# Relation aggregation with its mixing block spread over two rounds, four sum banks and bucket numbers read a group ahead

## The chip, the cores and the metric

The kernel runs on one core of one Trainium2 chip. The metric is the device time of one execution in microseconds (us). The median of three runs of the kernel before is 4787.1 us (4783.79 to 4789.54).

## The reference, cut to what matters

The network has two layers on a graph of 3125 nodes with 256 features and 53125 directed edges. The part that the change touches belongs to the second layer. For each of six relation types, rows of `transformed` are gathered by source node and summed by destination node; next to it, and independent of it, a linear-attention block with a small MLP works on the nodes.

```python
# relation aggregation: 53125 edges, 6 types
transformed = einsum('ni,rio->rno', x, W) + b[:, None, :]
agg = zeros((6, 3125, 256)).at[edge_types, dst].add(transformed[edge_types, src])
# mixing block (attention state kv and k-sum are already folded into `fold` and `kb`)
q   = elu(x_norm @ Wq) + 1
msg = layer_norm(((q / (q @ ksum + 1e-6)) @ kv) @ Wm) * g1 + b1
h   = relu(concat(x_norm, msg) @ W1)
out = x_in + x_norm + layer_norm(h @ W2) * g2 + b2
```

## The kernel before, in words

Edges have been sorted by bucket, which is a block of 125 destination nodes and a relation (25 x 6 = 150 buckets), and each bucket is padded to whole tiles of 128 edges. There are 576 tile places. Counting the edges in the inputs by bucket fills 454 of them; the other 122 hold index 0 in every row, so each of their 128 row reads goes to row 0 of `transformed`. `tb_c` holds the bucket number of each tile.

`aggregate_and_mix` does two jobs in one pass: 24 rounds of 12 groups of 2 tiles. Node block t+1 of the mixing block is worked on during round t.

- **GpSimd (POOL)** issues one indirect DMA per tile into one of NG group buffers of `gath`; it waits on `used` before it fills a buffer again.
- **TensorE (PE)**, function `sums`, waits for the gather (`gathered`), the one-hot matrix (`hot_ready`) and a free sum bank (`added`), and multiplies the gathered rows with the one-hot matrix into `prod`. A tile takes two products, which are four matmul records in the trace, so a group is 8 records.
- **VectorE (DVE)**, function `add_group`, reads the two bucket numbers of the group from `tb_c` into registers (`tile_numbers`, line 478 in the trace), waits on `used`, and per tile adds `prod` to the accumulator `sT` at the address that the number gives (line 1768) and makes the one-hot matrix of a later group (line 1759). It waits on `summed` after each tile and then frees the bank with `added`.
- **The mixing block** is cut into pieces that stand between the groups, in the same place of each engine's program. On TensorE: `pq` (group 0), `pd` (2), `po` (4), `pt` (6), `hid` (8), `py` (10). On VectorE: lower part of the ELU (0), `q1` and `base` (1), the division `rr` (2), statistics of `po` (4), `ma` (5), statistics of `py` (10), `y` (11). On ScalarE: exponential, two square roots, `mT`, `hr`.
- **SyncE (SP)** fetches a 125 KB block of turned rows (`xTt`) and one of own rows (`xt`) and stores `y`, once a round.

All queues are in order. A piece of the mixing block that waits holds up every group behind it on its engine. Rounds are a hardware loop (`Fori`), so the wait values and the addresses of `tb_c` and `tab` are computed in registers.

Of the kernel before, what the change touches and what calls it, by code (L numbers as in the profile page):

```python
# [1667 lines left out]
def aggregate_and_mix(nc, ph, cn, so, source, acc, w, kept, x_d, xT_d, out_d):  # L1668

    G, NG, GR = 2, 4, 12  # L1670
# [4 lines left out]
    prod = [ph.ps(f"prod{s}", [128, G, 2 * P]) for s in range(2)]  # L1675
    gathered, hot_ready, used = ([ph.sem(f"{n}{g}") for g in range(NG)] for n in ("gathered", "hot_ready", "used"))
    added, summed = [ph.sem(f"added{s}") for s in range(2)], ph.sem("summed")
# [4 lines left out]
    xt, xTt = ph.sb("xt", [P, D]), ph.sb("xTt", [128, KC, P])  # L1682
    low, q1, rr = ph.sb("low", [128, 2, P]), ph.sb("q1", [128, 2, P]), ph.sb("rr", [128, 2, P])
    base, ma, mT, hr, y = ph.sb("base", [P, D]), ph.sb("ma", [P, D]), ph.sb("mT", [128, KC, P]), ph.sb("hr", [128, 4, P]), ph.sb("y", [P, D])
    st, mv, ve, sd, rs = (ph.sb(n, [P, 2, c]) for n, c in (("st", 6), ("mv", 2), ("ve", 1), ("sd", 1), ("rs", 1)))
    pq, pd, po = ph.ps("pq", [128, 2, P]), ph.ps("pd", [128, 2, P]), ph.ps("po", [P, 512])
    pt, hid, py = ph.ps("pt", [128, KC, P]), ph.ps("hid", [128, 4, P]), ph.ps("py", [P, 512])
    x_in, xT_in, stored = ph.sem("x_in"), ph.sem("xT_in"), ph.sem("stored")
    q_made, lowered, exped, q_ready, d_made, qn_ready, o_made = (
        ph.sem(n) for n in ("q_made", "lowered", "exped", "q_ready", "d_made", "qn_ready", "o_made"))  # L1690
    var_ready, rooted, ma_ready, turned, mT_ready, h_made, relued, y_made, y_ready, based, steps = (
        ph.sem(n) for n in ("var_ready", "rooted", "ma_ready", "turned", "mT_ready", "h_made", "relued", "y_made", "y_ready",
                            "based", "steps"))
    CH = 11
# [4 lines left out]
    with nc.Block() as block:  # L1699
# [9 lines left out]
        @block.sync  # L1709
        def _(sp):  # L1710
            def fetch(t):
                sp.wait_ge(h_made, t + 1)
                sp.dma_start(xTt[:, :, :], xT_d[:, bass.ds(t, 1), :, :].rearrange("p a k f -> p (a k) f")).then_inc(xT_in, 16)
                sp.wait_ge(based, t + 1)
# [5 lines left out]
            sp.sem_inc(h_made, 1)  # L1720
            sp.sem_inc(based, 1)
            fetch(0)
            with sp.Fori(0, rounds) as r:
                fetch(r + 1)
                store(r)
            store(rounds)
            sp.wait_ge(stored, 16 * NT + 16)

        @block.scalar
        def _(act):  # L1730
            def mix(t, g):
                if g == 0:
                    act.wait_ge(lowered, t + 1)
                    nc.scalar.activation(low[:, :, :], low[:, :, :], ACT.Exp).then_inc(exped, 1)
                if g == 4 or g == 10:
                    i = g // 10
                    act.wait_ge(var_ready, t * 2 + i + 1)
                    nc.scalar.activation(sd[:, i, :], ve[:, i, :], ACT.Sqrt).then_inc(rooted, 1)
                if g == 6:
                    act.wait_ge(turned, t + 1)  # L1740
                    nc.scalar.activation(mT[:, :, :], pt[:, :, :], ACT.Copy).then_inc(mT_ready, 1)
                if g == 8:
                    act.wait_ge(h_made, t + 2)
                    for m in range(4):
                        ins = nc.scalar.activation(hr[:, m, :], hid[:, m, :], ACT.Relu, bias=w["hb"][:, m:m + 1])
                    ins.then_inc(relued, 1)
            for g in range(GR):
                mix(0, g)
            with act.Fori(0, rounds) as r:
                for g in range(GR):  # L1750
                    mix(r + 1, g)

        @block.vector
        def _(dve):
# [8 lines left out]
            def add_group(r, g, last):  # L1763
                numbers = tile_numbers(nc, "vector", so.tb, r * (GR * G) + g * G, G)
                dve.wait_ge(used[g % NG], r * (GR // NG) + (g // NG + 2))
                for j in range(G):
                    a = one(acc[:, bass.ds(numbers[j], 1), :])
                    nc.vector.tensor_tensor(a, a, prod[g % 2][:, j, :], ALU.add).then_inc(summed, 1)  # L1768
                    if g + 2 < GR:
                        one_hot(r, g + 2, j)  # L1770
                    elif not last:
                        one_hot(r + 1, g + 2 - GR, j)
# [3 lines left out]
            def stats(t, i, src, chain):  # L1776
# [3 lines left out]
                nc.vector.tensor_scalar(ve[:, i, :], mv[:, i, 1:2], EPS, None, ALU.add).then_inc(var_ready, 1)  # L1780

            def mix(t, g):

                if g == 0:
                    dve.wait_ge(q_made, t + 1)
                    nc.vector.tensor_scalar(low[:, :, :], pq[:, :, :], 0.0, None, ALU.min).then_inc(lowered, 1)
                if g == 1:
                    dve.wait_ge(exped, t + 1)
                    nc.vector.scalar_tensor_tensor(q1[:, :, :], pq[:, :, :], 0.0, low[:, :, :], ALU.max, ALU.add).then_inc(q_ready, 1)
                    dve.wait_ge(x_in, t * 16 + 16)  # L1790
                    dve.wait_ge(y_ready, t + 1)
                    nc.vector.tensor_scalar(base[:, :], xt[:, :], lift[:, bass.ds(t, 1)], drop[:, bass.ds(t, 1)],
                                            ALU.mult, ALU.add).then_inc(based, 1)
                if g == 2:
                    chain = Chain(dve, steps, t * CH)
                    dve.wait_ge(d_made, t + 1)
                    dve.wait_ge(q_ready, t + 2)
                    chain(nc.vector.tensor_scalar(rr[:, :, :], pd[:, :, :], 1e-6, None, ALU.add))
                    chain(nc.vector.reciprocal(rr[:, :, :], rr[:, :, :]))
                    nc.vector.tensor_tensor(rr[:, :, :], q1[:, :, :], rr[:, :, :], ALU.mult).then_inc(qn_ready, 1)  # L1800
                if g == 4:
                    dve.wait_ge(o_made, t + 1)
                    stats(t, 0, po[:, 0:D], Chain(dve, steps, t * CH + 2))
                if g == 5:
                    chain = Chain(dve, steps, t * CH + 4)
                    dve.wait_ge(rooted, t * 2 + 1)
                    chain(nc.vector.reciprocal(rs[:, 0, :], sd[:, 0, :]))
                    nc.vector.tensor_scalar(ma[:, :], po[:, 0:D], mv[:, 0, 0:1], rs[:, 0, :], ALU.subtract, ALU.mult).then_inc(ma_ready, 1)
                if g == 10:
                    dve.wait_ge(y_made, t + 1)  # L1810
                    stats(t, 1, py[:, 0:D], Chain(dve, steps, t * CH + 5))
                if g == 11:
                    chain = Chain(dve, steps, t * CH + 7)
                    dve.wait_ge(rooted, t * 2 + 2)
                    dve.wait_ge(stored, t * 16 + 16)
                    chain(nc.vector.reciprocal(rs[:, 1, :], sd[:, 1, :]))
                    chain(nc.vector.tensor_scalar(y[:, :], py[:, 0:D], mv[:, 1, 0:1], rs[:, 1, :], ALU.subtract, ALU.mult))
                    chain(nc.vector.tensor_tensor(y[:, :], y[:, :], w["g2"][:, :], ALU.mult))
                    chain(nc.vector.tensor_tensor(y[:, :], y[:, :], base[:, :], ALU.add))
                    nc.vector.tensor_tensor(y[:, :], y[:, :], w["b2"][:, :], ALU.add).then_inc(y_ready, 1)  # L1820
            for s in range(2):
                dve.sem_inc(added[s], 1)
            dve.sem_inc(stored, 16)
            for g in range(2):
                for j in range(G):
                    one_hot(0, g, j)
            for g in range(GR):
                mix(0, g)
# [881 lines left out]
```

## Time and profile before

| what | value |
|---|---|
| median of 3 runs | 4787.1 us |
| profiled execution, its own time | 4790.54 us |
| span of its trace | 4788.8 us |
| TensorE busy | 3315.9 us (69%) |
| VectorE busy | 2511.3 us (52%) |
| GpSimd busy | 2152.3 us (45%) |
| ScalarE busy | 920.5 us (19%) |
| mean granted TensorE clock | 0.804 |
| first gather of the stage to the last `y` | 2518.6 to 3465.6 us |

The program is a series of stages that are separated by barriers. Busy shares over the whole span mix stages with different limits; the stage in question is a fifth of the span, and its own rows are shown below. The difference between the profiled execution's time and its span (1.7 us) lies around the trace.

### The profile page before, as it was taken

To read this page: it belongs to the slowest core of one execution; us is meant where nothing else is said; L and a number is where in the kernel's file an instruction comes from. 1 tells how busy PE (TensorE), PEld (TensorE's weight loads), DVE (VectorE), ACT (ScalarE), POOL (GpSimd) and SP (SyncE) were. 2 spreads that over 40 slices of the span, in tenths; PEclk is the share of its full clock that TensorE was granted. 3 is DMA by queue.
4 is the path that set the end of the run, shared out by engine and by line. 5 is a ranking of instruction groups with operands and counts; after the bars stand their busy time and mean duration, and the time that the engine had idled before them with its cause. 6 is when DMAs were issued, how large, how long until landed. Compare 5 with 4: busy or idle time off the path is not lost. (4 is left out here: it accounts for less than half of the span.)

```text
span 4788.8 us, 70744 instructions
## 1 busy us (share of the span) xinstructions
PE 3315.9 (69%) x17840; PEld 2584.3 (54%) x17841; DVE 2511.3 (52%) x7717; ACT 920.5 (19%) x2171; POOL 2152.3 (45%) x2212
## 2 busy tenths in 40 slices
PE   1755627666438997672976777776699999457695
PEld 0543314444338886441445666666567777457684
DVE  4457938888618887566345656665523333222001
ACT  0300000000014552210111111111033333034342
POOL 2756757777567772454725666665400000000102
PEclk7977759888659998555987777777699999678897
DMA  1100013333402222002332333338700000230112
GB/s 54 24 6 4 2 45 100 101 106 105 96 3 37 43 42 54 21 2 107 106 102 84 93 94 95 95 93 84 75 8 5 5 5 5 88 123 5 44 32 70
DMA packets 198691, 271.22 MB, mean 57 GB/s; under 512 B 75437, under 2 KB 159517, under 8 KB 197107
## 3 DMA queue, kind: packets, MB, share of 16 engines
q0 software_dynamic: 91392, 145.04, 15.2%
q1 hardware_dynamic: 107111, 124.13, 8.2%
q8 instruction: 62, 1.02, 0.1%
q14 instruction: 126, 1.03, 0.1%
HBM read 203.13 MB, written 65.82 MB: 56 GB/s over the span
## 5 line engine op out<-in xcount | busy, mean ns | idle before, releaser
L1706 POOL DMA_INDIRECT r_gath<-transformed,tab_c x576 | 549.5, 954 | 392.9 <-PE r_prod L1847 252.7
L224 POOL DMA_INDIRECT table_wc<-wc_rec,wc_addr x416 | 410.1, 986 | 375.9 <-issue 124.3
L1847 PE MATMUL r_prod<-r_hot,r_gath 128*128 128x125 f32 x2304 | 416.4, 345 | 193.2 <-DVE r_hot L1759 142.7
L224 POOL DMA_INDIRECT table_ka<-ka_rec,ka_addr x416 | 405.8, 975 | 245.8 <-issue 125.2
L531 POOL DMA_INDIRECT ag_gath<-support,ka_tab x448 | 426.5, 952 | 178.1 <-issue 135.7
L1847 PEld LDWEIGHTS r_prod<-r_hot,r_gath 128*128 128x128 f32 x2304 | 382.2, 253 | 226.9 <-DVEq L1774 122.4
L2420 POOL DMA_INDIRECT by_expert<-f_nodes,f_pos x25 | 29.6, 1183 | 957.5 <-DVE f_pos L2395 950.2
L1768 DVE TENSOR_TENSOR r_sT<-r_sT,r_prod 128x250 f32 x576 | 239.5, 416 | 355.3 <-issue 168.8
L683 PE MATMUL ag_prod<-ag_gath,ag_hot 128*125 128x256 f32 x896 | 283.7, 472 | 188.8 <-DMA ag_gath<-support,ka_tab 185.5
L1234 DVE SCALAR_TENSOR_TENSOR bm_acc<-bm_pen,b_ge,bm_acc 128x125 bf16 x1152 | 325.3, 345 | 44.0 <-DVE bm_acc L1234 15.1
L683 PEld LDWEIGHTS ag_prod<-ag_gath,ag_hot 128*125 128x125 f32 x896 | 196.3, 229 | 265.8 <-DMA ag_gath<-support,ka_tab 226.5
L1185 POOL DMA_INDIRECT b_ge<-gat_rows,kb_tab x288 | 282.9, 982 | 91.7 <-issue 87.5
L1971 PE MATMUL r_pqk<-r_sc_T,r_w 128*128 128x375 f32 x800 | 264.8, 489 | 17.7 <-ACT r_sc_T L2040 17.6
L556 DVE TENSOR_TENSOR x<-x,ag_prod 125x256 f32 x448 | 188.3, 420 | 100.5 <-PE ag_prod L683 67.8
L1110 PE MATMUL bm_hid<-xT,bu_w 128*128 128x125 f32 x1600 | 197.7, 278 | 52.4 <-PEq L64 52.4
L1110 PEld LDWEIGHTS bm_hid<-xT,bu_w 128*128 128x128 f32 x1600 | 197.6, 195 | 57.9 <-issue 52.5
L156 ACT ACT_TABLE_LOAD x4 | 5.1, 1283 | 1136.5 <-PEq L64 1136.5
L1120 PE MATMUL bm_y<-bu_w,bm_hT 128*125 128x256 f32 x800 | 195.5, 388 | 34.5 <-DVE bm_ys L1139 34.2
L2252 PE MATMUL f_hid<-f_rT,f_w 128*128 128x128 f32 (+1 forms) x1824 | 218.0, 278 | 1.9 <-ACT f_rT L2278 1.9
L2252 PEld LDWEIGHTS f_hid<-f_rT,f_w 128*128 128x128 f32 x1824 | 213.4, 194 | 4.4 <-ACT f_rT L2278 2.8
L1971 PEld LDWEIGHTS r_pqk<-r_sc_T,r_w 128*128 128x128 f32 x800 | 152.3, 193 | 116.2 <-ACT r_sc_T L2040 17.8
L546 DVE TENSOR_SCALAR ag_hot<-ramp,ka_tab 128x125 f32<-128x125 f32 x448 | 163.3, 366 | 36.8 <-PEq L64 36.8
(547 smaller groups left out, 6328.4 us busy)
## 6 DMA issues: line engine op xcount, KB each, us to landing
transformed<-c_tr SPq DMA_DIRECT2D x75, 250.0 KB
expert_out<-bm_ys SPq DMA_DIRECT2D x100, 125.0 KB
r_gath<-transformed,tab_c POOLq DMA_INDIRECT x576, 2.8
f_wd<-in_L_ffn_Wd_dram SPq DMA_DIRECT2D x8, 1024.0 KB
ag_gath<-support,ka_tab POOLq DMA_INDIRECT x448
table_ka<-ka_rec,ka_addr POOLq DMA_INDIRECT x416
table_wc<-wc_rec,wc_addr POOLq DMA_INDIRECT x416, 3.3
e_y_head<-expert_out SPq DMA_DIRECT2D x1, 6500.0 KB
```

The costliest lines, as they stand in the source:

```text
L224: nc.gpsimd.indirect_dma_start(self.table, bass.IndirectOffsetOnAxis(ap=self.addr[:, c:c + 1], axis=0), self.rec[:, c, :], None).then_inc( ...
L531: nc.gpsimd.indirect_dma_start(gath[:, b, t % G, :], None, source, bass.IndirectOffsetOnAxis(ap=tab[:, t, 0:1], axis=0)).then_inc(gathered ...
L683: ins = nc.tensor.matmul(prod[k % 2][j // 2][0:P, j % 2, :], hot[:, g, j, :], gath[:, g, j, :], start=True, stop=True)
L1110: ins = self.nc.tensor.matmul(self.hid[n % 2][:, m, :], self.w1[:, e, k, m * 128:(m + 1) * 128], self.xT[:, k, t, :], start=(k == 0), stop ...
L1120: ins = self.nc.tensor.matmul(self.y[n % 2][:, 0:D], self.hT[:, n % 2, m, :], self.w2[:, n % N_EXP0, m, :], start=(m == 0), stop=(m == sel ...
L1185: nc.gpsimd.indirect_dma_start(ge[:, t, :], None, source, bass.IndirectOffsetOnAxis(ap=tab[:, t, 0:1], axis=0)).then_inc(gathered[g], 16)
L1234: nc.vector.scalar_tensor_tensor(a, pen[:, t % NP, :], ge[:, t, 16 + h:17 + h], a, ALU.subtract, ALU.min).then_inc(least, 1)
L1706: nc.gpsimd.indirect_dma_start(gath[:, b, t % G, :], None, source, bass.IndirectOffsetOnAxis(ap=tab[:, t, 0:1], axis=0)).then_inc(gathered ...
L1768: nc.vector.tensor_tensor(a, a, prod[g % 2][:, j, :], ALU.add).then_inc(summed, 1)
L1847: ins = nc.tensor.matmul(prod[g % 2][:, j, h * P:(h + 1) * P], gath[:, b, j, h * 128:(h + 1) * 128], hot[:, b, j, :], start=True, stop=True)
L1971: ins = nc.tensor.matmul(pqk[i % 2][:, :], w[:, k, c * 128:(c + 1) * 128], sc_T[:, s, k, 3 * P * hh:3 * P * (hh + 1)], start=(k == 0), sto ...
L2252: ins = nc.tensor.matmul(self.hid[s][m // 4][:, m % 4, :], self.w1[:, k, m * 128:(m + 1) * 128], self.rT[:, k, :], start=(k == 0), stop=(k ...
```

## The change

The sum banks `prod` go from 2 to 4, the gather buffers from 4 to 6 groups, and one-hot matrices are made 4 groups ahead instead of 2. Room in PSUM comes from putting `pq` with `pd` into one bank and `po` with `pt` into another. The loops over rounds are written out. The mixing block of node block t now takes two rounds: its first half (`pq` at group 0, `pd` at 4, `po` at 8) in round t-1, its second half (`pt` at 1, `hid` at 5, `py` at 9) in round t, with `y` made after group 1 of round t+1 (`finish`). The lower part of the ELU, the scaling of `po` to `ma`, and the scaling of `xt` move from VectorE to ScalarE; the normalised row is applied as a scale and a shift. The turned rows are fetched twice a round (`xq` and `xh`). The bucket numbers of group g+1 are read inside group g.

```diff
-    G, NG, GR = 2, 4, 12
+    G, NG, GR, PB, LEAD = 2, 6, 12, 4, 4
-    prod = [ph.ps(f"prod{s}", [128, G, 2 * P]) for s in range(2)]
+    prod = [ph.ps(f"prod{s}", [128, G, 2 * P]) for s in range(PB)]
+    qd, ot = ph.ps("qd", [128, 4, P]), ph.ps("ot", [128, 512])
...
         def _(act):
+            def first_half(t, g):
+                if g == 2:
+                    act.wait_ge(q_made, t + 1)
+                    nc.scalar.activation(low[:, :, :], pq, ACT.Relu, scale=-1.0).then_inc(lowered, 1)
                     act.wait_ge(lowered, t + 1)
-                    nc.scalar.activation(low[:, :, :], low[:, :, :], ACT.Exp).then_inc(exped, 1)
+                    nc.scalar.activation(low[:, :, :], low[:, :, :], ACT.Exp, scale=-1.0).then_inc(exped, 1)
...
+                if g == 11:
+                    act.wait_ge(scaled, t + 1)
+                    nc.scalar.activation(ma[:, :], po, ACT.Identity, scale=rs[:, 0, :], bias=shift[:, :]).then_inc(ma_ready, 1)
...
+            def add_group(r, g, numbers, last):
+                following = None
                 dve.wait_ge(used[g % NG], r * (GR // NG) + (g // NG + 2))
                 for j in range(G):
                     a = one(acc[:, bass.ds(numbers[j], 1), :])
-                    nc.vector.tensor_tensor(a, a, prod[g % 2][:, j, :], ALU.add).then_inc(summed, 1)
+                    nc.vector.tensor_tensor(a, a, prod[g % PB][:, j, :], ALU.add).then_inc(summed, 1)
+                    if g + LEAD < GR:
+                        one_hot(r, g + LEAD, j)
...
+                    if j == G - 1 and g + 1 < GR:
+                        following = numbers_of(r, g + 1)
                     dve.wait_ge(summed, r * (GR * G) + (g * G + j + 1))
-                dve.sem_inc(added[g % 2], 1)
+                dve.sem_inc(added[g % PB], 1)
+                return following
...
+            def one_round(r, first, last):
+                numbers = numbers_of(r, 0)
                 for g in range(GR):
-                    add_group(r, g, last)
-                    mix(r + 1, g)
-            with dve.Fori(0, rounds - 1) as r:
-                one_round(r, False)
+                    numbers = add_group(r, g, numbers, last)
+                    if g == 1 and not first:
+                        finish(r - 1)
+                    first_half(r + 1, g)
+                    second_half(r, g)
```

The order of VectorE's instructions between two plain groups, before. `r_sT` is the accumulator; the wait named `so_ka_tab_started` is `summed` and `ka_scattered3` is `used` (semaphores keep the name of their first owner).

```order
L1768 TENSOR_TENSOR r_sT<-r_sT,r_prod 128x250
L1759 ISA
L1759 TENSOR_SCALAR r_hot<-ramp,tab_c 128x125
L478 ISA [waits so_ka_tab_started]
L478 TENSOR_LOAD tb_c
L1768 REGISTER_ALU [waits ka_scattered3]
L1768 ISA x3
```

The same place in the changed kernel, where `a2_gate` is `summed` and `so_ka_tab_based` is `used`.

```order
L1807 TENSOR_TENSOR r_sT<-r_sT,r_prod 128x250
L1795 TENSOR_SCALAR r_hot<-ramp,tab_c 128x125
L478 TENSOR_LOAD tb_c
L1807 REGISTER_ALU [waits a2_gate,so_ka_tab_based]
L1807 ISA x3
```

The read of the numbers (`TENSOR_LOAD`) has moved from behind the wait on `summed` to ahead of it, and the register arithmetic of the loop is gone.

TensorE around `pd` (group 2) before; `a2_gate` is here the wait for `q1`.

```order
L1847 MATMUL r_prod<-r_hot,r_gath 128x125 x3
L1861 REGISTER_ALU
L1863 MATMUL r_pd<-r_q,kb 128x125 [waits a2_gate]
L1863 MATMUL r_pd<-r_q,kb 128x125
L1847 MATMUL r_prod<-r_hot,r_gath 128x125 [waits so_ka_tab_lotted,ka_cleared,wc_scattered1]
```

TensorE in the changed kernel from `pd` (group 4; `ag_lotted` is the wait for `q1`) through the sums of group 5 to `hid`, whose pairs of rows for `xh` and `mT` go on to eight in all before the sums of group 6.

```order
L1910 MATMUL r_qd<-r_q,kb 128x125 [waits ag_lotted]
L1910 MATMUL r_qd<-r_q,kb 128x125
L1894 MATMUL r_prod<-r_hot,r_gath 128x125 [waits co_ka_tab_loaded,ka_scattered3,wc_scattered3]
L1894 MATMUL r_prod<-r_hot,r_gath 128x125 x3
L1931 MATMUL r_hid<-r_xh,r_w 128x125 [waits r4_relued,r4_mT_ready,a2_kv_ready]
L1931 MATMUL r_hid<-r_xh,r_w 128x125
L1931 MATMUL r_hid<-r_mT,r_w 128x125 x2
```

`pd`, which waits for VectorE, has moved from six groups ahead of `hid` to one group ahead of it.

## Rows read from the trace of the kernel before

**Rows 1.** The page's list of costliest groups: the gathers

```profile
L1706 POOL DMA_INDIRECT r_gath<-transformed,tab_c x576 | 549.5, 954 | 392.9 <-PE r_prod L1847 252.7
```

**Rows 2.** Waits, 2540 to 3465 us: total, times, longest

```profile
POOL r_gath L1706 <- PE r_prod L1847: 252.7, 155, 15.1
...
DVE r_sT L1768 <- issue: 168.8, 217, 1.4
...
PE r_prod L1847 <- DVE r_hot L1759: 142.7, 98, 3.6
```

**Rows 3.** Timeline, VectorE: start, duration, idle before and its releaser

```profile
3005.05 0.42 DVE L1768 TENSOR_TENSOR r_sT<-r_sT,r_prod 128x250 f32 x1 [0.57 <-issue]
...
3006.14 0.28 DVE L1759 TENSOR_SCALAR r_hot<-ramp,tab_c 128x125 f32<-128x125 f32 x1
...
3007.39 0.41 DVE L1768 TENSOR_TENSOR r_sT<-r_sT,r_prod 128x250 f32 x1 [0.98 <-issue]
...
3012.08 0.54 DVE L1808 TENSOR_SCALAR r_ma<-r_po,r_mv,r_rs 125x256 f32<-125x256 f32 x1
...
3458.79 0.41 DVE L1768 TENSOR_TENSOR r_sT<-r_sT,r_prod 128x250 f32 x1 [0.81 <-issue]
```

**Rows 4.** Line 478 in 3011.8 to 3013.2 us: min/median/max ns, start

```profile
L478 DVEq TENSOR_LOAD <-tb_c x1: 524/524/524, 3012.2 to 3012.2; - x1
```

**Rows 5.** Timeline, VectorE: first and last instruction of `rr`, statistics, `y`

```profile
3001.86 0.42 DVE L1798 TENSOR_SCALAR r_rr<-r_pd 128x250 f32<-128x250 f32 x1
...
3004.07 0.42 DVE L1800 TENSOR_TENSOR r_rr<-r_q,r_rr 128x250 f32<-128x250 f32 x1
...
3008.70 0.43 DVE L1777 BATCH_NORM_STATS2 r_st<-r_po 125x6 f32<-125x256 f32 x1
...
3009.50 0.15 DVE L1780 TENSOR_SCALAR r_ve<-r_mv 125x1 f32<-125x1 f32 x1
...
3029.71 0.16 DVE L1816 RECIPROCAL r_rs<-r_sd 125x1 f32<-125x1 f32 x1
...
3031.41 0.42 DVE L1820 TENSOR_TENSOR r_y<-r_y,r_b 125x256 f32<-125x256 f32 x1
```

**Rows 6.** Timeline, TensorE: sums of two groups, `hid`'s start, sums, `pd`

```profile
3013.69 3.62 PE L1847 MATMUL r_prod<-r_hot,r_gath 128*128 128x125 f32 x16
...
3017.10 1.06 PE L1881 MATMUL r_hid<-r_xTt,r_w 128*128 128x125 f32 x4
...
3021.52 1.95 PE L1847 MATMUL r_prod<-r_hot,r_gath 128*128 128x125 f32 x16
...
3037.03 1.21 PE L1863 MATMUL r_pd<-r_q,kb 128*128 128x125 f32 x4 [0.51 <-DVE r_q L1789]
```

**Rows 7.** Windows: length, busy by engine, granted clock, DMA share, GB/s

```profile
3013.50:3015.50 2.00, 2.00 (x11) 2.00 (x11) 0.79 (x3) 0.38 (x1) 0.00 (x0) 0.50 0.18 57
```

**Rows 8.** The gathers of the stage up to 3243 us

```profile
L1706 POOL DMA_INDIRECT r_gath<-transformed,tab_c x456: 941/949/1043, 2518.6 to 3242.4; - x152
```

**Rows 9.** Windows: PE, PEld, DVE, ACT, POOL busy, clock, DMA, GB/s

```profile
3100.00:3200.00 100.00, 68.76 (x394) 62.37 (x392) 62.54 (x185) 13.18 (x25) 62.53 (x67) 0.78 0.34 95
...
3300.00:3340.00 40.00, 27.02 (x150) 24.61 (x150) 20.13 (x60) 3.20 (x8) 21.11 (x22) 0.71 0.91 84
```

**Rows 10.** Timeline of the first layer's aggregation, TensorE: two of its last groups (4 tiles)

```profile
1257.89 3.52 PE L683 MATMUL ag_prod<-ag_gath,ag_hot 128*125 128x256 f32 x8 [2.55 <-DMA ag_gath<-support,ka_tab]
...
1264.59 3.57 PE L683 MATMUL ag_prod<-ag_gath,ag_hot 128*125 128x256 f32 x8 [2.49 <-DMA ag_gath<-support,ka_tab]
```

**Rows 11.** Windows: an undisturbed stretch of the first layer's aggregation

```profile
900.00:1000.00 100.00, 68.04 (x252) 42.88 (x250) 88.88 (x257) 0.00 (x0) 75.63 (x80) 0.88 0.37 106
```

**Rows 12.** Timeline, VectorE: first statistics and last `y` of the stage

```profile
2529.65 0.43 DVE L1777 BATCH_NORM_STATS2 r_st<-r_po 125x6 f32<-125x256 f32 x1 [2.16 <-PE r_po L1869]
...
3465.22 0.42 DVE L1820 TENSOR_TENSOR r_y<-r_y,r_b 125x256 f32<-125x256 f32 x1
```

More of the change, by code:

```diff
@@ L1719, in store @@
                 sp.dma_start(one(rows(out_d)[:, bass.ds(t, 1), :]), y[:, :]).then_inc(stored, 16)
[L1720 to L1725, printed above, removed]
+            turned_rows(0, xq, xq_in)
+            turned_rows(0, xh, xh_in)
+            own_rows(0)
+            sp.wait_ge(q_made, 1)
+            turned_rows(1, xq, xq_in)
+            def one_round(r, first, last):
+                if not last:
+                    sp.wait_ge(q_made, r + 2)
+                    turned_rows(r + 2, xq, xq_in)
+                if not first:
+                    store(r - 1)
+                    own_rows(r)
+                sp.wait_ge(h_made, r + 2)
+                turned_rows(r + 1, xh, xh_in)
+            one_round(0, True, False)
+            for r in range(1, rounds - 1):
+                one_round(r, False, False)
+            one_round(rounds - 1, False, True)
+            store(rounds - 1)
+            own_rows(rounds)
             store(rounds)
@@ L1746, in mix @@
                     ins.then_inc(relued, 1)
+                if g == 11:
+                    act.wait_ge(var_ready[1], t + 1)
+                    nc.scalar.activation(sd[:, 1, :], ve[:, 1, :], ACT.Sqrt).then_inc(rooted[1], 1)
             for g in range(GR):
-                mix(0, g)
-            with act.Fori(0, rounds) as r:
+                first_half(0, g)
+            for r in range(0, rounds):
                 for g in range(GR):
-                    mix(r + 1, g)
+                    first_half(r + 1, g)
+                    second_half(r, g)
+            for g in range(GR):
+                second_half(rounds, g)
         @block.vector
@@ L1779, in stats @@
                 chain(nc.vector.bn_aggr(mv[:, i, :], st[:, i, :]))
[L1780 to L1787, printed above, removed]
-                    dve.wait_ge(exped, t + 1)
[L1789 to L1795, printed above, removed]
+                nc.vector.tensor_scalar(ve[:, i, :], mv[:, i, 1:2], EPS, None, ALU.add).then_inc(var_ready[i], 1)
@@ L1821, in _, with second_half @@
-            for s in range(2):
+                    stats(0, po, Chain(dve, steps_a, t * CA + 2))
+                if g == 11:
+                    dve.wait_ge(rooted[0], t + 1)
+                    dve.wait_ge(ma_ready, t + 1)
+                    Chain(dve, steps_a, t * CA + 4)(nc.vector.reciprocal(rs[:, 0, :], sd[:, 0, :]))
+                    nc.vector.scalar_tensor_tensor(shift[:, :], mv[:, 0, 0:1], -1.0, rs[:, 0, :], ALU.mult, ALU.mult).then_inc(scaled, 1)
+            def second_half(t, g):
+                if g == 11:
+                    dve.wait_ge(y_made, t + 2)
+                    stats(1, py[:, 0:D], Chain(dve, steps_b, t * CB))
@@ new lines, in finish @@
+            def finish(t):
+                chain = Chain(dve, steps_b, t * CB + 2)
+                dve.wait_ge(rooted[1], t + 1)
+                dve.wait_ge(based, t + 1)
+                dve.wait_ge(stored, t * 16 + 16)
+                chain(nc.vector.reciprocal(rs[:, 1, :], sd[:, 1, :]))
+                chain(nc.vector.scalar_tensor_tensor(y[:, :], py[:, 0:D], mv[:, 1, 0:1], w["g2"][:, :], ALU.subtract, ALU.mult))
+                chain(nc.vector.scalar_tensor_tensor(y[:, :], y[:, :], rs[:, 1, :], xt[:, :], ALU.mult, ALU.add))
+                nc.vector.tensor_tensor(y[:, :], y[:, :], w["b2"][:, :], ALU.add).then_inc(y_ready, 1)
@@ L1822, in _ @@
+            for s in range(PB):
                 dve.sem_inc(added[s], 1)
             dve.sem_inc(stored, 16)
-            for g in range(2):
+            for g in range(LEAD):
                 for j in range(G):
@@ L1827, in _, with one_round @@
             for g in range(GR):
-                mix(0, g)
-            def one_round(r, last):
+                first_half(0, g)
+            def one_round(r, first, last):
+                numbers = numbers_of(r, 0)
                 for g in range(GR):
-                    add_group(r, g, last)
-                    mix(r + 1, g)
-            with dve.Fori(0, rounds - 1) as r:
-                one_round(r, False)
-            one_round(rounds - 1, True)
+                    numbers = add_group(r, g, numbers, last)
+                    if g == 1 and not first:
+                        finish(r - 1)
+                    first_half(r + 1, g)
+                    second_half(r, g)
+            one_round(0, True, False)
+            for r in range(1, rounds - 1):
+                one_round(r, False, False)
+            one_round(rounds - 1, False, True)
+            finish(rounds - 1)
+            for g in range(GR):
+                second_half(rounds, g)
+            finish(rounds)
         @block.tensor
```

140 lines of the change are left out of this document (67 added, 73 removed).

## The prediction

> **What bounds the kernel now.** I read the page's list of costly groups first, then the waits of the stage alone, then one round in the timeline, and last the busy time by window. The gathers are the stage's largest group: 576 of 954 ns, with 392.9 us of idle time before them, of which 252.7 us are waits for TensorE to free a buffer [rows 1, 2]. GpSimd is therefore not the bound. Left alone it issues 80 gathers in 100 us, or 1.25 us each, as the first layer's aggregation does while VectorE is 89% busy [rows 11]; 24 of them are 30.1 us per round. Here a round takes longer: 67 gathers in 100 us are 1.49 us each in that window [rows 9], and over the whole first part the 456th gather starts 723.8 us after the first, 1.59 us each or 38.1 us a round with the start included [rows 8]. TensorE is 69% busy, VectorE 63% [rows 9]; neither is full. They wait for each other: TensorE waits 142.7 us for one-hot matrices that VectorE makes only two groups ahead, and VectorE stands 168.8 us with nothing to wait for but the issue of its next instruction [rows 2]. So a round is a loop of dependences through TensorE and VectorE.
>
> The reader should see that last wait in one group: VectorE starts group after group 2.34 us apart (3005.05 to 3007.39), of which 0.98 us are idle between the one-hot and the next add [rows 3]. The read of the two bucket numbers is 524 ns of that [rows 4].
>
> The stage has a second part. After the 456th gather the DMA share goes from 0.34 to 0.91 and only 22 gathers start in 40 us (1.82 us each) [rows 8, 9]. These are the 122 empty tiles that all read row 0. The first layer's last tiles do the same with 16 gathers in flight: its groups of 4 come every 6.70 us, 1.68 us each [rows 10]. That part is set by the transfers, whatever the engines do.
>
> **The change, part by part.** I price the first part by the time T of a round, then add start, tail and end.
>
> *A plain group on VectorE.* Two adds and two one-hots take 1.36 us (2.34 less 0.98) [rows 3]. In the last round before, which is already written out, the gap is 0.81 us instead of 0.98 [rows 3], so writing out alone is worth 0.17 us and bounds the new group from above at 2.17 us. Does the read ahead hide the 0.52 us? It runs in VectorE's queue, not in the engine: one such read starts at 3012.2, while `ma` occupies the engine from 3012.08 to 3012.62 [rows 3, 4]. Moved ahead of the wait on `summed`, it can start beside the last add and one-hot. Then about 0.1 us of it sticks out and the address arithmetic behind it stays: I take 1.80 us, with 1.36 (all hidden) and 2.17 as ends.
>
> *Where the waits go.* With four banks and a lead of four, no one-hot is late any more. But `pd` on TensorE waits for `q1`, which VectorE makes after group 3, and stands ahead of the sums of 5, `hid`, and the sums of 6. TensorE cannot use its four banks past that point. The loop that remains is: `q1` to `pd` to sums 5 to `hid` to sums 6 on TensorE, then groups 6 to 11 and 0 to 3 on VectorE, and `q1` again.
>
> TensorE's leg: hop to `pd` 0.1; sums of 5 at 1.8, half of 16 records in 3.62 us, at a granted clock of 0.50, which is 1.2 GHz [rows 6, 7]; `pd`, 4 such records, 0.9 (its row shows 1.21 with the modelled end); `hid` 5.3; sums of 6 at 0.97, half of 1.95 [rows 6]. For `hid` the row gives 4.4 us (3017.10 to 3021.52) after a longer busy stretch; its 32 records all at the slow pace (0.226 each) would be 7.2, all at the fast pace (0.122) 3.9. TensorE comes out of a wait here, so I go above the row. Together 9.1 us.
>
> VectorE's leg: 0.3 to start; group 6 with `rr` 1.36 + 0.15 + 2.63 (3001.86 to 3004.49) + 0.05 = 4.2; groups 7, 8, 9 plain 5.4; group 10 with statistics 1.36 + 0.15 + 0.95 (3008.70 to 3009.65) + 0.05 = 2.5; group 11 with reciprocal and shift 0.36, the second statistics 0.95 and the one read of numbers that is not ahead, about 0.6, together 3.35; group 0 1.8; group 1 with `y` 1.36 + 0.2 + 1.6 = 3.2; group 2 1.8; group 3 with `q1` 1.9 [rows 3, 5]. `y` was 2.12 us and loses one 0.46 us operation [rows 5]. Sum 24.5 us. The lower ELU, `ma` and `base`, which leave VectorE (0.42, 0.54 and 0.43 us), are not in the sum; ScalarE has room (13% busy) [rows 9] and its results are wanted a group or more later, so they cost nothing. Were ScalarE late by one table load, the loop would grow by as much.
>
> T = 9.1 + 24.5 = 33.6; I add 0.3 for semaphore hops that I have not itemised: **33.9 us**.
>
> *Start.* Before, the whole mixing block of node block 0 precedes the first sums. Now its second half comes later: the first add can follow the first statistics (2529.65) by about 3 us, 14 us after the first gather. The 456th gather needs the buffer of group 5 in round 18. That is 14 + 7.1 (groups 0 to 3 of round 0, at 1.8) + 2.7 (`pd`, sums 5) + 18 T = 23.8 + 18 T = 634.0 us, against 723.8.
>
> *Tail and end.* 120 gathers at 1.72 us, between 1.68 [rows 10] and 1.82 [rows 9] because six buffers keep more in flight while 125 KB more are fetched each round, are 206.4; landing 2.8. Then the last sums and adds (3), `ma`, `pt`, `mT` (2), `hid` (5.3), `hr` and `py` (3), statistics and `y` (3): 17.3 us, some 10 more than before because the last block's second half has nothing beside it. Together 226.5 against 223.2 (3242.4 to 3465.6) [rows 8, 12].
>
> Gain = 723.8 - (23.8 + 18 T) + 223.2 - 226.5 = 696.7 - 18 T = 86.5 us. The profiled execution took 4790.5 us (span 4788.8), 3.4 above the median. 4790.5 - 86.5 = 4704.0, or **4701 us** on the median's scale.
>
> *A rule against it.* The gathers' own pace must hold while VectorE gets denser. The row has VectorE 89% busy, with the same kind of one-hot, and 80 gathers in 100 us [rows 11]. The Trainium skill, "SBUF — State Buffer", section "SBUF: two separate sides", says that VectorE and GpSimd share a port pair that is locked for a whole instruction, so that a two-port VectorE operation keeps GpSimd from writing descriptors. By the row the gathers stay at 1.25 us; by that rule each could wait out a one-hot.
>
> **Rivals.**
> - *A, gather-bound.* If TensorE keeps the high clock through `hid`, its leg is about 0.1 + 0.5 + 0.97 + 3.9 + 0.97 = 6.4 and T is 30.9, next to GpSimd's 30.1. For it: denser work. Against it: `pd` still follows a wait. Gain 140, 4647 us.
> - *B, slow clock.* The leg wholly at the slow pace is 0.1 + 0.9 + 1.8 + 7.2 + 1.8 = 11.8; T is 36.3. Gain 43, 4744 us.
> - *C, the other side.* The read is not hidden: the queue starts it only when the one-hot has left it, and a group start costs what it does in the loop, 2.34 us. Ten group starts in VectorE's leg, 0.54 each, make T 39.3: 4798 us, slower. It decides from T = 38.7, which is 0.48 us on each of the ten. Against it: the read beside `ma` [rows 3, 4].
> - *D, gathers wait for one-hots.* 1.25 + 0.28 [rows 3] is 1.53 us each, 698 us to the 456th: gain 23, 4764 us. Nothing in rows 11 shows it. This is how the port rule of the Trainium skill would come out.
> - *E, no change*: more banks, but T stays at 38.5 because another in-order wait replaces the old one, 4783 us.
>
> **How the numbers follow.** My forecast (T from 32 to 35.5, 4670 to 4730) gets 0.60, A 0.15, B 0.12, C 0.06, D 0.02, E 0.05. The predicted time is the forecast's. The range reaches to A and past B, 4640 to 4757, and leaves out C, D and E and the ends. A measurement of this kernel can tell about 0.2%, or 10 us. Faster is the forecast with A, B, D and a part of E: 0.90. Same 0.04, slower 0.06.
>
> **What the changed kernel's profile would show.** The 456th gather some 634 us after the first. Plain group starts 1.8 us apart where TensorE is not waited for; no wait of TensorE for one-hots, a new one of some 4 us a round ahead of `pd`, and one of VectorE for the sums of group 6, which stand behind `hid`. ScalarE no later than its users. In the tail about 1.72 us a gather; at the end some 17 us between the last gather's landing and the last `y`. The prediction is wrong if a group stays near 2.2 us, if the clock through `hid` differs, or if TensorE's new wait stands somewhere else.

## The result and the profile after

| | before | after |
|---|---|---|
| median of 3 runs | 4787.1 us | 4724.1 us (4716.8 to 4730.8) |
| ratio | | 0.9869, 95% interval 0.9843 to 0.9894 |
| profiled execution, its span | 4790.5, 4788.8 us | 4716.8, 4715.0 us |
| first gather to last `y` | 2518.6 to 3465.6, 947.0 us | 2515.5 to 3397.1, 881.6 us |
| 456th gather behind the first | 723.8 us | 636.9 us (forecast 634.0) |
| mean round, gathers 73 to 432 | 37.5 us | 34.1 us (forecast 33.9) |
| 456th gather to last `y` | 223.2 us | 244.7 us (forecast 226.5) |

The kernel is 63 us faster; the forecast was 86.5 us, to 4701 us. The spans differ by 73.8 us: 65.4 lie in the stage and 8.4 outside it, where nothing was changed. The execution profiled after is the fastest of its three.

The gathers up to the 456th, by line, with count, duration, first and last start; they answer to [rows 8].

```profile
L1709 POOL DMA_INDIRECT r_gath<-transformed,tab_c x456: 940/946/1206, 2515.5 to 3152.4; - x152
```

VectorE in the timeline of after, a plain group; this answers to [rows 3].

```profile
3026.19 0.42 DVE L1807 TENSOR_TENSOR r_sT<-r_sT,r_prod 128x250 f32 x1 [0.45 <-issue]
...
3027.99 0.42 DVE L1807 TENSOR_TENSOR r_sT<-r_sT,r_prod 128x250 f32 x1 [0.44 <-issue]
```

The groups start 1.80 us apart, not 2.34, and the gap ahead of an add is 0.44 us, not 0.98. The one loop of the round, on TensorE, from `pd` to the next `pd`:

```profile
3011.71 1.22 PE L1910 MATMUL r_qd<-r_q,kb 128*128 128x125 f32 x4 [7.07 <-DVE r_q L1827]
3012.72 1.91 PE L1894 MATMUL r_prod<-r_hot,r_gath 128*128 128x125 f32 x8
3014.43 1.06 PE L1931 MATMUL r_hid<-r_xh,r_w 128*128 128x125 f32 x4
...
3018.88 2.84 PE L1894 MATMUL r_prod<-r_hot,r_gath 128*128 128x125 f32 x24
...
3045.16 1.22 PE L1910 MATMUL r_qd<-r_q,kb 128*128 128x125 f32 x4 [6.74 <-DVE r_q L1827]
```

And on VectorE, `q1` and the first add of group 6:

```profile
3011.24 0.42 DVE L1827 SCALAR_TENSOR_TENSOR r_q<-r_qd,r_low 128x250 f32<-128x250 f32 x1 [0.15 <-issue]
...
3020.28 0.42 DVE L1807 TENSOR_TENSOR r_sT<-r_sT,r_prod 128x250 f32 x1 [3.95 <-PE r_prod L1894]
...
3044.69 0.42 DVE L1827 SCALAR_TENSOR_TENSOR r_q<-r_qd,r_low 128x250 f32<-128x250 f32 x1 [0.17 <-issue]
```

The reader should see `pd` wait 7 us for `q1`, then the sums of 5 and `hid` (4.45 us) ahead of the sums of 6, and VectorE wait for these: from the end of `q1` to the add 8.6 us. The rest of the 33.45 us between two `pd` is VectorE: from that add to the end of the next `q1` 24.8 us. The waits of the stage, answering to [rows 2]:

```profile
ACT r_xt L1769 <- DMA r_xt<-x_before: 292.9, 24, 29.7
...
DVE r_sT L1807 <- PE r_prod L1894: 192.9, 55, 11.5
...
PE r_qd L1910 <- DVE r_q L1827: 139.0, 23, 7.5
POOL r_gath L1709 <- PE r_prod L1894: 134.1, 51, 10.8
...
DVE r_sT L1807 <- issue: 87.6, 165, 1.5
```

The wait for one-hots (142.7 us before) is gone and the idle time by issue has halved; a wait of 139 us for `q1` has come. The first row is ScalarE's wait for `xt`, at most 29.7 us. The gathers of the tail and how long they take to land, after (the trace has a landing for 20 of the last 120 gathers, for 90 before):

```profile
L1709 POOL DMA_INDIRECT r_gath<-transformed,tab_c x122: 940/946/1091, 3151.1 to 3358.2; - x122
...
DMA to landing us min/median/max: 4.8/12.3/17.8
```

The same of before:

```profile
DMA to landing us min/median/max: 3.6/9.4/12.2
```

The timeline of after, near the end (SPq is SyncE's queue):

```profile
3350.00 0.77 SPq L1718 DMA_DIRECT2D r_xt<-x_before  x1
...
3358.18 0.98 POOL L1709 DMA_INDIRECT r_gath<-transformed,tab_c  x1 [0.30 <-issue]
...
3371.34 0.60 ACT L1769 ACTIVATE r_xt<-r_xt,drop,lift 125x256 f32<-125x256 f32 x1 [24.96 <-DMA r_xt<-x_before]
3371.85 1.11 ACT L1775 ACTIVATE r_hr<-r_hid,r_hb 128x125 f32<-128x125 f32 x4
...
3373.01 3.78 PE L1938 MATMUL r_py<-r_w,r_hr 128*125 128x256 f32 x8 [4.78 <-ACT r_hr L1775]
...
3376.58 2.67 PE L1894 MATMUL r_prod<-r_hot,r_gath 128*128 128x125 f32 x16
...
3382.00 0.42 DVE L1807 TENSOR_TENSOR r_sT<-r_sT,r_prod 128x250 f32 x1 [0.33 <-DVE r_sT L1807]
```

The fetch of `xt` lands 21 us after its issue (the wait of 24.96 us begins 3.6 us ahead of the issue), ScalarE waits for it, `hr` stands behind it, `py` behind `hr`, and the sums behind `py`. The last sums end at 3379.2, 21.0 us behind the start of the last gather; the last `y` follows 17.9 us later. The last add ends at 3382.4.

### The profile page after: what moved, and what is told of

The parts are those of the page before. It is cut to its first block and busy times, and to the rows that moved or that the text cites. A ratio compares the mean times of both kernels' runs of the same rounds, so it can differ in the third digit from the quotient of the medians.

```text
span 4715.0 us, 68697 instructions
## 1 busy us (share of the span) xinstructions
PE 3197.6 (68%) x17840; PEld 2493.7 (53%) x17841; DVE 2475.9 (53%) x7642; ACT 953.2 (20%) x2246; POOL 2151.2 (46%) x2212
## 5 line engine op out<-in xcount | busy, mean ns | idle before, releaser
L683 PE MATMUL ag_prod<-ag_gath,ag_hot 128*125 128x256 f32 x896 | 277.9, 465 | 181.6 <-DMA ag_gath<-support,ka_tab 179.5
L1894 PE MATMUL r_prod<-r_hot,r_gath 128*128 128x125 f32 x2304 | 319.8, 294 | 16.0 <-DMA r_gath<-transformed,tab_c 14.9
L1894 PEld LDWEIGHTS r_prod<-r_hot,r_gath 128*128 128x128 f32 x2304 | 306.7, 210 | 25.1 <-DMA r_gath<-transformed,tab_c 18.2
L2022 PE MATMUL r_pqk<-r_sc_T,r_w 128*128 128x375 f32 x800 | 261.9, 485 | 15.3 <-ACT r_sc_T L2091 15.1
L1110 PEld LDWEIGHTS bm_hid<-xT,bu_w 128*128 128x128 f32 x1600 | 196.3, 194 | 57.7 <-issue 52.4
L1120 PE MATMUL bm_y<-bu_w,bm_hT 128*125 128x256 f32 x800 | 195.2, 387 | 35.0 <-DVE bm_ys L1139 34.7
```

The lines of the kernel that those rows point to most:

```text
L683: ins = nc.tensor.matmul(prod[k % 2][j // 2][0:P, j % 2, :], hot[:, g, j, :], gath[:, g, j, :], start=True, stop=True)
L1110: ins = self.nc.tensor.matmul(self.hid[n % 2][:, m, :], self.w1[:, e, k, m * 128:(m + 1) * 128], self.xT[:, k, t, :], start=(k == 0), stop ...
L1120: ins = self.nc.tensor.matmul(self.y[n % 2][:, 0:D], self.hT[:, n % 2, m, :], self.w2[:, n % N_EXP0, m, :], start=(m == 0), stop=(m == sel ...
L1894: ins = nc.tensor.matmul(prod[g % PB][:, j, h * P:(h + 1) * P], gath[:, b, j, h * 128:(h + 1) * 128], hot[:, b, j, :], start=True, stop=True)
L2022: ins = nc.tensor.matmul(pqk[i % 2][:, :], w[:, k, c * 128:(c + 1) * 128], sc_T[:, s, k, 3 * P * hh:3 * P * (hh + 1)], start=(k == 0), sto ...
```

## The experiments

Theory: a round is the loop of the prediction, and the shorter group start (the read ahead) is most of the gain. Rival: the sizes (banks, buffers, lead). Of the tail: ScalarE's late `xt` against transfers that set the pace by themselves. Each kernel was timed beside the kernel before on its own chip (medians there 4776.6, 4776.6 and 4775.8 us, 10.5 to 11.3 us less than in the result; the changed kernel again, e9, is only 4.4 us less, so its gain is 56 us there). "First" is from the first gather to the 456th, "tail" from there to the last `y`, "round" the mean of gathers 73 to 432.

| run | median, us | ratio, 95% | below before | round | first | tail |
|---|---|---|---|---|---|---|
| e1 | 4756.6 | 0.9954 (0.9937 to 0.9970) | 20.0 | 36.6 | 686.0 | 237.1 |
| e2 | 4732.1 | 0.9905 (0.9889 to 0.9922) | 44.5 | 35.3 | 682.6 | 215.0 |
| e3 | 4727.6 | 0.9891 (0.9872 to 0.9910) | 49.0 | 35.0 | 660.2 | 229.6 |
| e4 | 4718.9 | 0.9876 (0.9850 to 0.9903) | 57.7 | 34.2 | 646.4 | 233.2 |
| e5 | 4718.2 | 0.9875 (0.9859 to 0.9892) | 58.5 | 34.7 | 653.2 | 233.7 |
| e6 | 4688.5 | 0.9818 (0.9802 to 0.9835) | 88.1 | 34.3 | 644.8 | 203.6 |
| e7 | 4645.0 | 0.9719 (0.9703 to 0.9735) | 131.7 | 30.2 | 571.8 | 233.7 |
| e8 | 4585.3 | 0.9599 (0.9583 to 0.9615) | 191.4 | 30.1 | 570.4 | 179.5 |
| e9 | 4719.7 | 0.9879 (0.9864 to 0.9895) | 56.1 | 34.4 | 645.3 | 239.8 |
| e10 | 4706.9 | 0.9855 (0.9840 to 0.9870) | 68.9 | 35.3 | 682.8 | 188.0 |
| e11 | 4694.1 | 0.9829 (0.9814 to 0.9844) | 81.6 | 33.7 | 628.0 | 234.9 |

### e1: the read put back

```diff
-                following = None
+                numbers = numbers_of(r, g)
                 dve.wait_ge(used[g % NG], r * (GR // NG) + (g // NG + 2))
...
-                    if j == G - 1 and g + 1 < GR:
-                        following = numbers_of(r, g + 1)
```

> The changed kernel, with one thing undone: the two bucket numbers of a group are again read at the start of that group, behind the previous group's last wait on summed. Banks, buffers, lead, written-out rounds and the split mixing block stay. Loop theory (a round is q1, pd, sums of 5, hid, sums of 6, then ten groups on VectorE): each of the ten group starts grows by 0.37 us (2.17 less 1.80, the gap of a written-out group) to 0.54 us (2.34 less 1.80), so the round goes from 33.8 to between 37.5 and 39.2 us, and the kernel to between 4790 and 4820 us, no faster than the kernel before. Rival, the sizes (four banks, six buffers and a lead of four let the engines run past each other's stalls): the late read is absorbed by the banks, the round stays under 35 us, and the time is 4724 to 4745 us.

The time loses 43 of the 63 us (36 of e9's 56), so the sizes do not absorb the late read; but it stays below 4790 us and the round is 36.6, not 37.5 or more. VectorE in its timeline, from the add of group 6 over two plain group starts to `q1`:

```profile
2732.13 0.42 DVE L1807 TENSOR_TENSOR r_sT<-r_sT,r_prod 128x250 f32 x1 [4.56 <-PE r_prod L1890]
...
2738.79 0.42 DVE L1807 TENSOR_TENSOR r_sT<-r_sT,r_prod 128x250 f32 x1 [0.82 <-issue]
...
2740.97 0.42 DVE L1807 TENSOR_TENSOR r_sT<-r_sT,r_prod 128x250 f32 x1 [0.75 <-issue]
...
2758.77 0.42 DVE L1824 SCALAR_TENSOR_TENSOR r_q<-r_qd,r_low 128x250 f32<-128x250 f32 x1
```

A plain group is 2.18 us, as priced. But from the add of group 6 to `q1` VectorE takes 26.64 us (2732.13 to 2758.77) against 24.41 in the changed kernel (3020.28 to 3044.69): 2.2 us, where ten starts at 0.38 us each would be 3.8. Start by start, the nine starts of the leg grow by 3.0 us together (0.36 to 0.59 for six of them, 0.22 and 0.13 for groups 2 and 3, nothing for group 0, whose read is never ahead). And four pieces start 0.18 to 0.20 us sooner behind their group (`rr` 1.39 us behind its first add, 1.57 with the read ahead): the read stands ahead of the piece in VectorE's queue and holds it up a little.

### e2: the read ahead alone, on the kernel before

```diff
+                    if j == G - 1 and g + 1 < GR:
+                        following = numbers_of(r, g + 1)
                     dve.wait_ge(summed, r * (GR * G) + (g * G + j + 1))
```

> The kernel before, with only the read of the bucket numbers moved: those of group g+1 are read inside group g. Two banks, four buffers, a lead of two, the hardware loop and the old mixing block stay. Loop theory: in the kernel before, nine groups of VectorE lie in the loop (q1, pd, sums of 3, adds of 3 to 6, sums of 8, hid, sums of 9, adds of 9 to 11, 0 and 1), each shorter by 0.37 us (if the loop's own 0.17 us stays) to 0.54 us. The round goes from 37.6 to between 34.2 and 32.7 us and the kernel to between 4727 and 4700 us, about the whole gain of the change. Rival, the sizes: with two banks VectorE and TensorE still wait for each other, so a shorter group only waits longer, and the time is 4775 to 4787 us.

44.5 us by one moved read, where the whole change gives 63 (56 in e9); the rival (at most 12) falls. Both are just outside what I expected: the time 5 us above its range, the round (35.3) a us above. The start is the kernel before's: the first add comes 27.7 us after the first gather (28.0 before, 13.3 in the changed kernel).

### e3: the sizes put back

```diff
-    G, NG, GR, PB, LEAD = 2, 6, 12, 4, 4
+    G, NG, GR, PB, LEAD = 2, 4, 12, 2, 2
```

> The changed kernel with two banks, four group buffers and a lead of two, as before the change; the rest of the change stays. Loop theory: the bank and the one-hot that each step of the loop needs are ready before it even at two, so the round stays 33.8 us (34.5 at most) and the time is 4715 to 4737 us. Rival, the sizes: the round goes back towards 37 us and the time to 4770 us or more.

4727.6 us: the time is the loop theory's. The round is 0.6 to 0.9 us longer than the changed kernel's, more than I allowed. Its waits from 2700 to 3100 us:

```profile
PE r_prod L1894 <- DVEq L1815: 67.2, 55, 3.1
...
PE r_qd L1910 <- DVE r_q L1827: 6.3, 12, 1.1
```

With two banks TensorE no longer waits for `q1` (6.3 us, 84.2 with four banks in the same stretch); it waits for `added` instead, group by group. With four banks TensorE arrives earlier and waits ahead of `pd` instead.

### e4 and e5: ScalarE and the own rows

e4:

```diff
-                if g == 5:
+                if g == 9:
                     act.wait_ge(x_in, t * 16 + 16)
```

> The changed kernel with one piece of ScalarE moved: the scaling of xt stands behind hr (at group 9 instead of 5). Its user is y in the next round. Theory: in the tail the fetch of the block's own rows lands up to some 30 us after its issue, ScalarE waits for it in order, and hr, py and the groups behind py wait with it. With the piece moved, TensorE's 27 us of waits for hr in the tail go, 456th gather to last y goes from 245 to about 226 us, the round stays 33.8 us, and the time falls by some 18 us, from 4724 to about 4706 us. Rival: the tail is longer because six buffers keep more gathers of one row in flight and the transfers alone set its pace; then the tail stays at 240 us or more and the time at 4724 us.

e5:

```diff
-    xt, xq, xh = ph.sb("xt", [P, D]), ph.sb("xq", [128, KC, P]), ph.sb("xh", [128, KC, P])
+    xt, xq, xh = ph.sb("xt", [P, 2, D]), ph.sb("xq", [128, KC, P]), ph.sb("xh", [128, KC, P])
...
                     store(r - 1)
-                    own_rows(r)
+                    own_rows(r + 1)
```

> The changed kernel with two buffers for xt, the block's own rows fetched a round earlier than now (y lies in an old constant's place to make room). Revised theory of the tail, after the run with the moved scaling: the tail's 120 gathers take no longer than forecast; what is longer is the end, since with six buffers the last gather is queued behind eleven others that read the same row and lands some 20 us after its issue, not 2.8. On top of it the fetch of xt, also 20 to 30 us in that queue, stalls ScalarE. With xt a round early ScalarE waits for it nowhere; the 32 us of TensorE's waits for hr in the tail go; 456th gather to last y comes to about 230 us (245 in the changed kernel, 233 with the scaling behind hr), last gather to last y stays at some 36 to 39 us, and the time is some 75 us below the kernel before (63 in the changed kernel). Rival, that the late fetch costs nothing because the transfers set the tail's pace: 245 us stay.

Both shorten the tail by 11 us against the changed kernel's first profile, to 233 us; six us against e9, the same kernel again. e4 has only moved the wait: it still waits 58.6 us for `xt`, and behind it a square root comes 15.1 us late for VectorE once. Its waits from 3160 to 3380 us:

```profile
ACT r_xt L1775 <- DMA r_xt<-x_before: 58.6, 5, 28.6
...
DVE r_rs L1841 <- ACT r_sd L1757: 15.1, 1, 15.1
```

In the changed kernel (3150 to 3380 us), where `py` waits for `hr`:

```profile
ACT r_xt L1769 <- DMA r_xt<-x_before: 138.6, 5, 29.7
...
PE r_py L1938 <- ACT r_hr L1775: 31.8, 5, 8.5
```

In e5 the wait for `xt` is 11.1 us and that of `py` is gone, and the last gather to the last `y` is still 35.1 us (16.5 and 18.6 around the last sums; in the kernel before 10.6 and 5.8). So the expected tail came. The expected time didn't: the medians of e4, e5 and e9 lie within 2 us, so what the stall costs the kernel is not shown by its time, only by the tails of single executions (244.7 and 239.8 us with it, 233.2 and 233.7 without). Their first parts were longer than 636.9, as that of e9 is.

What the number of buffers does shows in e3 beside e5. Both wait for gathers ahead of their last sums, and `py` waits for no late `hr`; e3 has four group buffers, e5 six. TensorE in e3, whose last gather starts at 3376.6, and in e5, whose last starts at 3363.2:

```profile
3382.36 2.27 PE L1894 MATMUL r_prod<-r_hot,r_gath 128*128 128x125 f32 x16 [0.56 <-DMA r_gath<-transformed,tab_c]
```

```profile
3377.48 2.19 PE L1894 MATMUL r_prod<-r_hot,r_gath 128*128 128x125 f32 x16 [0.97 <-DMA r_gath<-transformed,tab_c]
```

The last sums end 8.0 us behind the start of the last gather with four buffers and 16.5 with six.

### e6: the empty tiles read different rows

```diff
-                chain(nc.vector.memset(s.tab[:, :, :], 0))
+                nc.vector.tensor_scalar(s.tab[:, :, 0], cn["ramp"][:, 0:T], cn["part"][:, 0:1], 26.0, ALU.add, ALU.mult)
```

> The changed kernel, with the table's empty places pointing at 128 different rows of transformed per tile (26 rows apart) instead of all at row 0; the one-hot matrix of an empty place is zero, so the sums are the same. Theory (122 tiles that read one and the same row are what slows the transfers): the tail runs at the pace of the other rounds, 24 gathers in about 34 us instead of 42; landing stays near 3 us; 456th gather to last y falls from 245 to about 205 us and the time to some 105 us below the kernel before (63 in the changed kernel). Rival (the empty tiles are slow for another reason, for instance the number of gathers in flight or the ScalarE stall): the tail stays at 42 us a round and the time at 63 us below.

The windows from 3180 to 3320 us, in the order of [rows 9]; the changed kernel, then e6:

```profile
3180.00:3320.00 140.00, 90.58 (x528) 83.20 (x528) 68.27 (x210) 18.31 (x39) 75.54 (x80) 0.73 0.93 87
```

```profile
3180.00:3320.00 140.00, 88.68 (x624) 84.46 (x624) 85.95 (x262) 24.87 (x52) 94.03 (x100) 0.84 0.36 108
```

The landing of e6's last 121 gathers (the trace has 20 of them):

```profile
DMA to landing us min/median/max: 2.6/2.7/3.1
```

The same number of gathers of the same size, each to 128 rows that lie 26 rows apart: the DMA share falls from 0.93 to 0.36 while 100 gathers start where 80 did, landing falls from 12.3 to 2.7 us, ScalarE starts on `xt` 4.3 to 4.7 us after its issue instead of 21 to 26, and the tail is 203.6 us (205 expected). The time is 88 us below, not 105: the first part took 644.8 us.

### e7, e8 and e11: the loop broken

```diff
             def first_half(t, g):
-                if g == 4:
+                if g == 5:
                     pe.wait_ge(q_ready, t + 1)
...
-                if g == 5:
+                if g == 6:
                     pe.wait_ge(xh_in, t * 16 + 16)
```

(and all other pieces at the groups that the expectation lists)

> The changed kernel with the mixing block's pieces put so that TensorE takes up a result of VectorE four groups after VectorE made it, and VectorE one of TensorE one group later: pq 0, q1 1, pd 5, rr 6, po 10, first statistics 11, then in the next round shift and ma 0, pt 4, hid 6, py 9, second statistics 10, y 11; xt in two buffers as in the run before. Loop theory: TensorE no longer waits for q1 next to hid, so the loop is broken, and a round is the larger of GpSimd's 24 gathers at 1.25 us (30.1 us) and VectorE's own work of some 29.5 us, 30.1 to 31.2 us together. With 18 rounds that is 52 to 70 us less than the changed kernel, with the tail's 12 us some 125 to 145 us below the kernel before. Rival, that TensorE's slow clock or VectorE's density bounds the round rather than the place of the waits: the round stays above 33 us.

> The pieces placed later, xt a round early and the empty places spread over different rows, together. If the theories of the loop and of the tail both hold, all 24 rounds take 30.1 to 31.2 us, the stage from first gather to last y some 755 us (882 in the changed kernel), and the time is some 180 to 200 us below the kernel before. If the gathers' own pace breaks down when nothing holds them back, the round is longer than 31.2 us and GpSimd's gathers longer than 960 ns.

> The kernel with the pieces placed later (round 30.1 us, bound by GpSimd), with the read of the bucket numbers put back to the group's start. Theory: without the loop what counts is VectorE's own row of work; twelve groups of 0.38 us more (2.18 less 1.80) on a row of some 29 us make VectorE the bound at 33.5 to 34.5 us a round, and the kernel some 70 us slower than with the read ahead, 60 to 75 us below the kernel before. If the late read is hidden once TensorE no longer waits, the round stays near 30.1 us and the time some 130 us below the kernel before.

Window 2700 to 3100 us of e7, and below it of e11:

```profile
2700.00:3100.00 400.00, 302.70 (x2056) 280.29 (x2055) 284.46 (x856) 81.24 (x171) 302.82 (x320) 0.88 0.43 122
```

```profile
2700.00:3100.00 400.00, 279.08 (x1857) 256.63 (x1855) 254.99 (x759) 71.21 (x151) 271.12 (x287) 0.85 0.38 110
```

320 gathers in 400 us are 1.25 us each, GpSimd's own pace: the round is 30.2 us, and the waits for `q1` and for buffers are gone from that stretch; TensorE waits for gathers instead (97.1 us). In e8 24 gathers take 30.0 to 30.4 us from first to last round, and the stage 749.9 us (2513.3 to 3263.2); at 4585 us it is the fastest version here. In e11 the late read costs 3.5 us a round and 49 us, even with no loop: VectorE's own row of work is then the bound. Between 2700 and 3100 us VectorE is busy for 255.0 us and idle by issue for 117.5, together 93%, and TensorE waits 105.3 us for one-hots:

```profile
DVE r_sT L1805 <- issue: 117.5, 149, 1.7
PE r_prod L1887 <- DVE r_hot L1793: 105.3, 71, 4.6
```

### e9: the changed kernel again

> The changed kernel itself once more, beside the kernel before on the chip of the following runs, to see how far its rounds repeat. If the first part is ruled by the places of the waits alone, the 456th gather starts 637 us after the first again and the ratio is 0.987. If the round also depends on when TensorE's clock rises and falls (the runs with only ScalarE's or the fetches' order changed had rounds of 36 to 38 us early in the stage where the changed kernel had 34), then some early rounds are longer here too, the 456th gather starts anywhere from 637 to 655 us after the first, and the executions of this one kernel spread over some 15 us.

Its five executions lie between 4710.0 and 4730.6 us, and the 456th gather comes at 645.3 us. Most of the difference to the first profile is in three rounds near the start (33.5, 36.0 and 35.5 us where there were 31.0, 34.1 and 33.8). The window 2560 to 2660 us of the changed kernel's first profile, of e9, and of e5:

```profile
2560.00:2660.00 100.00, 67.06 (x464) 64.11 (x463) 62.56 (x189) 17.37 (x39) 69.62 (x74) 0.87 0.39 112
```

```profile
2560.00:2660.00 100.00, 66.25 (x427) 62.00 (x428) 59.75 (x181) 18.45 (x38) 65.02 (x69) 0.81 0.36 104
```

```profile
2560.00:2660.00 100.00, 66.08 (x402) 61.80 (x401) 56.07 (x169) 15.83 (x35) 60.82 (x64) 0.76 0.34 98
```

TensorE is busy for the same 66 to 67 us each time, with 464, 427 and 402 matmuls, at a granted clock of 0.87, 0.81 and 0.76. The same kernel can meet more or less of the slow level (1.2 GHz) in these rounds. What tips it stays open.

### e10: two small edits on the kernel before

The edits of e2 and e6.

> The kernel before with two small edits: the bucket numbers read a group ahead, and the table's empty places spread over different rows. Loops, banks, buffers and the mixing block are as before. Theory: the read ahead is worth 44 us as before, and the tail's 120 gathers run at the round's pace of 35.3 us (176 us instead of 207 at one row), landing in 3 us; together some 75 to 80 us below the kernel before, so more than the whole change gives (63). Rival, that the slow transfers hurt only a kernel with six buffers: the tail keeps its 215 us and the gain stays at 44 us.

68.9 us below the kernel before, some 6 less than expected, and 13 us better in the median than the changed kernel beside it (e9), and though the intervals touch (0.9840 to 0.9870, 0.9864 to 0.9895), all four executions (4705.1 to 4708.7) lie below all five of e9. The tail's 120 gathers take 173.9 us and land in 2.7 us (median of the 30 that the trace has).

## Why the prediction was right, and where it missed

- **What bounds it; the loop and its price: shown.** T was forecast at 33.9 us. The mean is 34.1 us; between two `pd` of the shown round 33.45. TensorE's leg is 8.6 us (9.1 forecast; `hid` 4.45 and not 5.3), VectorE's 24.8 with `q1` (24.5 forecast). The wait ahead of `pd` is 6.0 us a round (139.0 in 23 waits), where the forecast said some 4. e7 moved only the places of the waits (with `xt` early), and the round fell to 30.2, GpSimd's 30.1.
- **The plain group at 1.80 us: shown**, also from the other side by e1 (2.18; 2.17 forecast as the upper end). The ten starts of rival C at 0.54 us each were priced too high: the read put back costs 2.2 us of VectorE's leg.
- **"With four banks and a lead of four, no one-hot is late any more": so it was**, but it is worth little: sizes put back leave 49 of the gain (e3; 56 in e9).
- **Start: right.** First add 13.3 us after the first gather (14 forecast); the 456th gather 2.9 us later than forecast in the first profile, 11 in e9.
- **Tail and end: missed, 244.7 against 226.5 us.** The 120 gathers took 205.8 us (206.4 forecast), and what follows the last add 14.7 (14.3: the 17.3 less 3 for the last sums and adds). The mis-sized term is "landing 2.8" with those 3 behind it: from the start of the last gather to the end of the last add it took 24.2 us, not 5.8. 2.8 us is the landing of stretches without tiles of one row (the median of before from 2630 to 3240 us); no row ahead of the prediction shows it. In the tail landing was 12.3 us in the median, with buffers for twelve such gathers, and 9.4 before, with buffers for eight. To the end of the last sums it was 8.0 us with four group buffers (e3), 16.5 with six (e5) and 21.0 with six and the stall below: some 8.5 us go with the buffers and 4.5 with the stall, read from single executions.
- **"[ScalarE's] results are wanted a group or more later, so they cost nothing": the second miss.** True for the engine's own time, not for what it waits for: the fetch of `xt` is slowed by the gathers of one row (21 us in the row shown), and in ScalarE's order its user stands ahead of `hr`. e4 and e5 without it are 11 us shorter in the tail than the first profile and 6 than e9. Against the first profile that lies partly in the gathers' 205.8 us (196.8 and 198.6), partly in the last sums; the medians do not show it.
- **The sum.** Forecast 86.5, less 2.9 (first part), less 18.2 (tail) is 65.4 in the stage, and 8.4 came from outside it. Of the 73.8 us between the spans the medians keep 63: the profiled execution before lay 3.4 us above its median, that after 7.3 below. Measured again, the gain is 56 us (e9), and what makes the two measurements differ is open.
- **Rivals.** A and B fall with T: `pd`, the sums of 5 and the first part of `hid` ran at the slow pace (granted clock 0.50 from 3012 to 3016 us), the rest at the fast one (0.98 from 3016.2 to 3018.8). C falls with the group start, E with T. D (gathers wait for one-hots): e7 has 320 gathers in 400 us with VectorE 71% busy. By the port rule of the Trainium skill, "SBUF — State Buffer", section "SBUF: two separate sides", a two-port VectorE operation would hold GpSimd's gathers up; in these 400 us no such wait shows.

## What to carry to other kernels

Price a moved wait by the loop that it closes and break the loop with the order of the pieces; more banks alone did little here (e3). A register read ahead of its wait was most of this change's gain, and alone it gave 44.5 us. A transfer's landing must be read in the stretch where it is used, and where an in-order engine waits for a fetch, everything behind that wait is held too.

## What was not expected of the hardware

Reading one row again and again is slow here: tiles whose 128 reads each go to row 0 take 1.75 us each (80 in 140 us, at a DMA share of 0.93) and land after 12.3 us; with rows 26 apart they land in 2.7 us at a share of 0.36 (e6). Why it is slow, and how far apart the rows must lie, no run tells. Other transfers suffer with them: `xt`, issued from SyncE, came 21 to 26 us after its issue, and ScalarE waited for it up to 29.7 us. The Trainium skill, "DMA: Bandwidth & Descriptors", section "Issuing engines are not separate DMA queues", says that transfers started by any engine run on the same sixteen DMA engines; the trace agrees, with those 21 to 26 us where `xt` in e6's tail comes after 4.3 to 4.7.

A register read of 0.52 us beside VectorE's work is not wholly free: a piece behind it starts 0.18 to 0.20 us later (e1).
